# Set-up of two cross attentions made in the stages before them, expert loads inside a stage, and reordered projection jobs in a quantised layer

## The edit

The set-up of a cross attention becomes a class, `CrossSetup`. Its context products, masks and diagonal keys are made at the end of the stage before: in the last tiles of the chunk attention for layer 0, in the last steps of the causal attention for layer 1 (there the score mask too, while keys and values are finished at the start of the cross stage). The expert loads are issued by SyncE inside the second cross attention, and the block between the stages is gone. In the quantised layer the projection jobs start one tile later, ScalarE copies a job's result one tile after TensorE was given it, TensorE waits for the copy of the tile before instead of its own, the buffers of the normalisation are three instead of two, the constants are made between the first steps of the cross attention, and the splits and the rotary work on GpSimd move to other tiles. The queries and keys before rotation, the weight scratch of the quantised layer, the set-up's tiles and the scratch of the experts share one buffer.

```diff
@@ -115,6 +121,7 @@
         self.ident = self.sb(ctx, "ident", [P, P])
         self.neg_half = self.sb(ctx, "neg_half", [P, 1])
         self.wide_weights = self.sb(ctx, "wide_weights", [P, KD, NQ * HD])
+        self.shared = self.sb(ctx, "shared", [P, 4 * SEQ])
...
+                    if at(u2, TILES - 1):
+                        following.pe_context(pe)
...
+                        following.act_keys(act)
...
+                    if at(u2, TILES - 2):
+                        following.dve_context(dve)
+                    if at(u2, TILES - 1):
+                        following.dve_keys(dve)
...
+class CrossSetup:
...
+    def pe_context(self, pe):
+
+        nc, core, weights = self.core.nc, self.core, self.weights
+        self.wait_loaded(pe)
+        for h in range(KD):
+            for k in range(KD):
+                last = nc.tensor.matmul(core.ps_q[:, h * P:(h + 1) * P], weights.wk[:, k, h * P:(h + 1) * P], weights.ctx_tr[:, k, :],
+                                        start=(k == 0), stop=(k == KD - 1))
+        last.then_inc(self.ctx_proj, 1)
+        pe.wait_ge(self.ctx_twice, 1)
+        for b in range(BATCH):
+            for k in range(KD):
+                last = nc.tensor.matmul(core.ps_c[:, b * D:(b + 1) * D], self.ctx_tr_twice[:, k, b, :, :], weights.wv[:, k, :],
+                                        start=(k == 0), stop=(k == KD - 1))
+        last.then_inc(self.ctx_proj, 1)
+
+    def act_keys(self, act):
+        nc, core, weights = self.core.nc, self.core, self.weights
+        self.wait_loaded(act)
+        act.wait_ge(self.ctx_proj, 1)
+        for h in range(KD):
+            last = nc.scalar.activation(self.k_tr[:, h, :], core.ps_q[:, h * P:(h + 1) * P], ACT.Identity, bias=weights.bk[:, h:h + 1])
+        last.then_inc(self.k_copied, 1)
+
+    def dve_context(self, dve):
+        nc, weights = self.core.nc, self.weights
+        self.wait_loaded(dve)
+        nc.vector.tensor_copy(self.ctx_tr_twice, weights.ctx_tr[:].rearrange("p k (b c) -> p k b c", b=BATCH).unsqueeze(3)
+                              .to_broadcast([P, KD, BATCH, 2, CTX])).then_inc(self.ctx_twice, 1)
+        dve.wait_ge(self.masks_ready, 2)
+        nc.vector.tensor_tensor(self.quarter_mask, self.head_mask[:, 0:self.QUARTER], self.head_mask[:, self.QUARTER:HALF_HEADS],
+                                ALU.add).then_inc(self.quarter_ready, 1)
+
+    def dve_score_mask(self, dve):
+
+        nc, mask = self.core.nc, self.weights.mask
+        dve.wait_ge(self.core.consts_ready, 2)
+        nc.vector.tensor_scalar_mul(mask[:], mask[:], -1e9 / self.SCORE_SCALE).then_inc(self.mask_step, 1)
+        nc.vector.tensor_copy(self.ident_r[:], self.core.ident[:]).then_inc(self.mask_step, 1)
+        dve.wait_ge(self.mask_step, 2)
+        nc.vector.tensor_copy(self.mask_parts[:, 0], mask[:]).then_inc(self.mask_step, 1)
+        dve.wait_ge(self.mask_step, 3)
+        nc.vector.tensor_tensor(self.mask_parts[:, 1], mask[:], self.mask_parts[:, 0].bitcast(F32), ALU.subtract).then_inc(self.mask_scaled, 1)
+
+    def dve_keys(self, dve):
+        nc = self.core.nc
+        dve.wait_ge(self.quarter_ready, 1)
+        dve.wait_ge(self.k_copied, 1)
+        for b in range(BATCH):
+            for h in range(KD):
+                last = nc.vector.tensor_tensor(
+                    self.k_diag[:, b, h, :, :], self.k_tr[:, h, b * CTX:(b + 1) * CTX].unsqueeze(1).to_broadcast([P, self.QUARTER, CTX]),
+                    self.quarter_mask.unsqueeze(2).to_broadcast([P, self.QUARTER, CTX]), ALU.mult)
+        last.then_inc(self.keys_ready, 1)
+
+    def dve_values(self, dve):
+        nc, core, weights = self.core.nc, self.core, self.weights
+        dve.wait_ge(self.ctx_proj, 2)
+        for b in range(BATCH):
+            nc.vector.tensor_tensor(self.v_rows[:, b, :], core.ps_c[:, b * D:(b + 1) * D], weights.bv_row[:], ALU.add).then_inc(self.v_copied, 1)
+        dve.wait_ge(self.v_copied, BATCH)
+        for b in range(BATCH):
+            v = self.v_rows[:, b, :].rearrange("p (j i d) -> p j i d", i=2, d=DEPTH)
+            last = nc.vector.tensor_tensor(
+                self.v_pairs[:, b, :].rearrange("p (j i d) -> p j i d", i=2, d=DEPTH), v,
+                self.pair_mask.unsqueeze(1).unsqueeze(3).to_broadcast([P, HEADS // 2, 2, DEPTH]), ALU.mult)
+        last.then_inc(self.values_ready, 1)
...
-    def pe_begin(pe):
-        pe.wait_ge(loaded, 16 * LOADS)
-
-        for h in range(KD):
-            for k in range(KD):
-                last = nc.tensor.matmul(core.ps_q[:, h * P:(h + 1) * P], wk[:, k, h * P:(h + 1) * P], ctx_tr[:, k, :],
-                                        start=(k == 0), stop=(k == KD - 1))
-        last.then_inc(ctx_proj, 1)
-        pe.wait_ge(ctx_twice, 1)
-        for b in range(BATCH):
-            for k in range(KD):
-                last = nc.tensor.matmul(core.ps_c[:, b * D:(b + 1) * D], ctx_tr_twice[:, k, b, :, :], wv[:, k, :],
-                                        start=(k == 0), stop=(k == KD - 1))
-        last.then_inc(ctx_proj, 1)
-        pe.wait_ge(ctx_ready, 1)
-        if masked:
-            pe.wait_ge(mask_scaled, 1)
...
+            if u1 == 0:
+                pe.wait_ge(setup.keys_ready, 1)
+                if masked:
+                    pe.wait_ge(setup.mask_scaled, 1)
...
-def stage_cross_attention(core, layer, weights):
+def stage_cross_attention(core, layer, weights, setup, following):

     nc = core.nc
     with core.stage() as ctx:
-        cross = cross_attention(core, ctx, layer, weights)
+        cross = cross_attention(core, ctx, layer, weights, setup)
         with nc.Block() as block:
+
+            @block.sync
+            def _(sp):
+                following.load(sp)

             @block.gpsimd
             def _(pool):
-                cross.pool_begin(pool)
                 for step in range(CROSS_STEPS):
                     cross.pool_step(pool, step)

             @block.tensor
             def _(pe):
-                cross.pe_begin(pe)
                 for step in range(CROSS_STEPS):
                     cross.pe_step(pe, step)

             @block.scalar
             def _(act):
-                cross.act_begin(act)
                 for step in range(CROSS_STEPS):
                     cross.act_step(act, step)

             @block.vector
             def _(dve):
-                cross.dve_begin(dve)
+                setup.dve_keys(dve)
+                setup.dve_values(dve)
...
-    JOBS = {0: [("bias",), ("q", 0, 0)], 1: [("q", 0, 1)], 2: [("v", 0)], 3: [("k", 0, 0)], 4: [("k", 0, 1)], 5: [("v", 1)],
-            6: [("v", 2)], 7: [("v", 3)], 8: [("q", 1, 0)], 9: [("q", 1, 1)]}
+    JOBS = {1: [("bias",), ("q", 0, 0)], 2: [("q", 0, 1)], 3: [("v", 0)], 4: [("k", 0, 0)], 5: [("k", 0, 1)], 6: [("v", 1)],
+            7: [("v", 2)], 8: [("v", 3)], 9: [("q", 1, 0)], 10: [("q", 1, 1)]}
     PIECES = [("q", 0, 0), ("q", 0, 1), ("k", 0, 0), ("k", 0, 1), ("q", 1, 0), ("q", 1, 1)]
     FIRST_V = SEQ_TILES // 2
     V_SLOTS = SEQ_TILES + 2
     MASKED = -1e30
     SETUPS = 4
-    Q_SPLIT_AT, K_SPLIT_AT = 6, 12
-    POOL_TURNS = {2: ("q", 0), 3: ("q", 1), 5: ("q", 2), 7: ("q", 3), 8: ("k", 0), 10: ("k", 1), 11: ("k", 2), 13: ("k", 3)}
+    Q_SPLIT_AT, K_SPLIT_AT = 8, 13
+    POOL_TURNS = {4: ("q", 0), 5: ("q", 1), 6: ("q", 2), 8: ("q", 3), 9: ("k", 0), 10: ("k", 1), 11: ("k", 2), 13: ("k", 3)}
...
-        self.q_raw, self.q_swapped, self.k_raw, self.k_swapped = (sb(n, [P, SEQ]) for n in ("q_raw", "q_swapped", "k_raw", "k_swapped"))
+        self.q_raw, self.q_swapped, self.k_raw, self.k_swapped = (core.shared[:, i * SEQ:(i + 1) * SEQ] for i in range(4))
...
-        for job in self.JOBS.get(u, ()):
+
+        for job in self.JOBS.get(u - 1, ()):
...
+    DEEP = 3
...
                     for u in finished(g):
+                        i = u % DEEP
                         act.wait_ge(offset_ready, u + 1)
-                        nc.scalar.activation(x_nat[:, u, :], z[u % 2][:], ACT.Identity, bias=offset[u % 2][:, 0:1],
-                                             scale=rstd[u % 2][:, 0:1]).then_inc(rows_done, 1)
+                        nc.scalar.activation(x_nat[:, u, :], z[i][:], ACT.Identity, bias=offset[i][:, 0:1],
+                                             scale=rstd[i][:, 0:1]).then_inc(rows_done, 1)
+                        front.act_jobs(act, u)
                         act.wait_ge(xt_ready, u + 1)
                         nc.scalar.copy(x_tr[:, :, u * P:(u + 1) * P], ps_xt[u % 2]).then_inc(xt_copied, 1)
-                        front.act_jobs(act, u)
...
-                            pe.wait_ge(xt_copied, u + 1)
+                            pe.wait_ge(xt_copied, u)
                             front.pe_jobs(pe, u)
...
                 def residual_and_moments(u):
-                    i = u % 2
+                    i = u % DEEP
                     dve.wait_ge(y_ready, u + 1)
-                    need(dve, rows_done, u - 1)
```

(73 more changed lines are left out.)

162 lines of the change are left out of this document (81 added, 81 removed).

## What the kernel has to compute

```python
x = _layernorm(x + _L0_attn_ref(x, ...))            # chunk attention, 64 tokens a chunk
x = _layernorm(x + _L0_xattn_ref(x, ctx_1024, ...)) # cross attention, 16 heads of 16, 64 context rows
x = _layernorm(x + _L0_ffn_ref(x, ...))             # MXFP4 fake-quantised 256 x 256 layer
x = _layernorm(x + _L1_attn_ref(x, ...))            # causal attention, 16 heads, 4 KV heads, rotary
x = _layernorm(x + _L1_xattn_ref(x, ctx_1024, ctx_1024, mask, ...))
x = _layernorm(x + _L1_ffn_ref(x, ...))             # 8 experts, top 2

# cross attention (layer 1; layer 0 is alike, without the mask)
_k = _split_heads(k @ Wk + bk)                      # k and v are ctx_1024: 64 rows a batch
_v = _split_heads(v @ Wv + bv)
score = jnp.einsum('bhqd,bhkd->bhqk', _q, _k) / scale + mask * -1000000000.0
attn = jax.nn.softmax(score, axis=-1)
o = jnp.einsum('bhqk,bhkd->bhqd', attn, _v)
```

## The kernel as it stood

| | before |
|---|---|
| time, median of 3 runs | 1468.55 us (1465.97 to 1470.62) |
| the profiled execution | 1468.86 us, its span 1467.1 us |
| TensorE busy | 1229.9 us (84%) |
| VectorE busy | 775.5 us (53%) |
| ScalarE busy | 669.4 us (46%) |
| GpSimd busy | 587.5 us (40%) |
| DMA | 56.02 MB, mean 38 GB/s |
| mean granted TensorE clock | 0.914 of full speed |

### Its profile

One profiled execution on the slowest core, in us unless ns is written; L12 is line 12 of the kernel. 1 busy time (PEld: TensorE's weight loads), 2 busy tenths in 40 slices (PEclk: granted clock), 3 DMA queues, 4 the chain that ended last, 5 costly groups with the idle time before them and its releaser, 6 DMA issues. The chain is left out here.

```text
span 1467.1 us, 24264 instructions
## 1 busy us (share of the span) xinstructions
PE 1229.9 (84%) x7903; PEld 852.5 (58%) x7904; DVE 775.5 (53%) x1427; ACT 669.4 (46%) x1967; POOL 587.5 (40%) x664
## 2 busy tenths in 40 slices
PE   7888598565999999999899999984993369999970
PEld 4444376434666767776666777763773346666640
DVE  2588699644345555563455556643886712222215
ACT  2698266223556556665555656631662012222212
POOL 1254277356435223323543222000665335555535
PEclk9999699776799999999999999997996569999995
DMA  9000000000010010001100001009001001111105
GB/s 299 20 1 1 0 2 1 8 22 15 16 30 15 16 29 16 15 1 30 25 20 15 16 1 44 2 1 333 12 1 37 29 20 45 46 46 43 46 33 172
DMA packets 36135, 56.02 MB, mean 38 GB/s; under 512 B 6529, under 2 KB 27393, under 8 KB 36033
## 3 DMA queue, kind: packets, MB, share of 16 engines
q1 hardware_dynamic: 32288, 44.47, 10.2%
q0 software_dynamic: 3744, 10.23, 2.1%
HBM read 34.90 MB, written 9.31 MB: 30 GB/s over the span
## 5 line engine op out<-in xcount | busy, mean ns | idle before, releaser
L1934 DVE TENSOR_REDUCE ga_neg_top<-ps 128x1 f32<-128x128 f32 (+7 forms) x256 | 181.9, 752 | 191.6 <-PE ps L1712 191.2
L1820 ACT ACTIVATE ga_e<-ps,ga_neg_top 128x128 f32<-128x128 f32 (+7 forms) x256 | 188.4, 744 | 7.8 <-DVE ga_neg_top L1934 7.1
L1829 ACT COPY ga_e_tr<-ps 128x512 f32<-128x512 f32 (+3 forms) x192 | 92.2, 480 | 174.4 <-PE ps L1721 171.7
L1721 PE MATMUL ps<-ident,ga_e 128*128 128x128 f32 x1152 | 165.1, 279 | 0.8 <-DVE ga_e_tr L1942 0.8
L1737 PE MATMUL ps<-ga_e_tr,ga_v 128*64 128x256 f32 x1152 | 151.7, 391 | 4.1 <-ACT ga_att L1837 3.5
L2368 PE MATMUL ps<-ex_gate_up,ex_scratch 128*128 x312 | 142.8, 601 | 0.5 <-ACT ex_scratch L2401 0.5
L1721 PEld LDWEIGHTS ps<-ident,ga_e 128*128 128x128 f32 x1152 | 123.2, 142 | 28.0 <-ACT ga_e L1820 14.7
L1942 DVE COPY ga_e_tr<-ps 128x128 f32<-128x128 f32 (+3 forms) x192 | 105.8, 551 | 35.1 <-PE ps L1721 34.8
L1892 POOL TENSOR_TENSOR ga_q_lo<-ga_q_raw,ga_q_hi 128x1024 fp32r<-128x1024 f32 x15 | 35.6, 2370 | 176.0 <-ACT ga_q_hi L1810 176.0
L1737 PEld LDWEIGHTS ps<-ga_e_tr,ga_v 128*64 128x64 f32 x1152 | 72.4, 136 | 49.0 <-issue 22.5
L2423 DVE TENSOR_TENSOR ex_scratch<-ex_scratch,ps 128x512 f32<-128x512 f32 x39 | 26.8, 688 | 136.5 <-ACT ex_scratch L2396 136.5
(11 more groups left out here) (327 smaller groups left out, 2529.5 us busy)
## 6 DMA issues: line engine op xcount, KB each, us to landing
ga_q_swapped<-ga_q_raw SPq DMA_DIRECT2D x64, 128.0 KB, 2.4
ex_gate_up<-in_ex_gate_up SPq DMA_DIRECT2D x1, 8192.0 KB, 23.0
ex_down<-in_ex_down SPq DMA_DIRECT2D x1, 4096.0 KB, 35.6
x_tr<-in_x_tr SPq DMA_DIRECT2D x4, 512.0 KB, 8.2
x_nat<-in_x SPq DMA_DIRECT2D x1, 2048.0 KB, 11.7
ga_k_swapped<-ga_k_raw SPq DMA_DIRECT2D x16, 128.0 KB, 2.4
xn_rows<-x_tr SPq DMA_DIRECT2D x8, 256.0 KB, 2.1
x_tr<-choice_rows SPq DMA_DIRECT2D x8, 256.0 KB, 5.6
```

What stands on the lines that cost most here:

```text
L1721: last = nc.tensor.transpose(ps_tr[n % 2][:, (kb - k0) * P:(kb - k0 + 1) * P], e[half][t % 2][:, kb * P:(kb + 1) * P], core.ident[:])
L1820: nc.scalar.activation(e[half][t % 2][:, 0:blocks(t) * P], ps_scores(t, half), ACT.Exp, bias=neg_top[t % 2][:, half:half + 1], accum_out=s ...
L1829: nc.scalar.copy(e_tr[g % 2][:, k0:k1, half, t % 2 * P:(t % 2 + 1) * P], ps_tr[n % 2][:, 0:(k1 - k0) * P].rearrange("p (k t) -> p k t", t= ...
L1934: nc.vector.tensor_reduce(neg_top[t % 2][:, half:half + 1], ps_scores(t, half), AX.X, ALU.max, negate=True).then_inc(top_ready, 1)
```

## Timing with the edit

Change in run time: -2.6%.

The kernel takes 1429.99 us (median of 4 runs, 1428.61 to 1431.83) against 1467.84 us before (the median of four runs): a ratio of 0.9741, 95% interval 0.9722 to 0.9761. That is 37.9 us less, in the predicted range of 1424 to 1450 us, 7 us under the predicted 1437. The profiled execution took 1428.61 us, its span is 1426.9 us.

The account below looks back on a forecast made before the run. It took stage boundaries and chains between engines, with TensorE idle, to bound what the change touches. 8.6 + 8.9 + 4.5 + 15 - 5 = 32 us saved gave 1437 us, range 1424 to 1450.

Parts of the forecast that it names:

- The expert loads: Block loading expert weights before the second cross attention: issuing loads inside that stage cuts TensorE's 10.41 us idle by about 8.6 us.
- The second set-up: Start of the second cross attention: with keys and masks made earlier, the first query product starts at once, saving 8.9 us.
- The first set-up: Start of the first cross attention: 6.4 us go, constants between early softmax steps take some back, net 4.5 us saved.
- The quantised layer: Copying one tile later with three buffers overlaps projection and normalisation: 1.5 us for each of ten tiles, 15 us saved.
- The price in the tails: Moved products cost some 4 us in the causal stage's tail and about 1 us in the first stage.
- The other side: Later GpSimd rotary work delays statistics, layer loses 15 us; inserted set-up stalls tails by 17 us: 1478 us; slower, chance 0.02.

## Review

### Why the prediction was right, and which of its steps missed

**The main cause.** Half of the 37.9 us comes from the quantised layer, where ScalarE no longer waits for each projection job of the causal attention, and where TensorE's clock is higher. With the order of these jobs alone put back (their tiles, their copies, TensorE's wait and the rotary work), the kernel took 1449.05 us, so that the order is worth 19.1 us. Two things make it up, the clock and the overlap. Most of it can be had through the clock alone: with the old order and idle transposes filling TensorE's waits, the kernel took 1433.32 us, with no change in who waits for whom. That is 15.7 of the 19.1 us in times, and in the traces 11.3 of the 18.2 us by which the old order lengthens the layer (counted from its first transpose to the causal stage's first score product). In the old order TensorE idles 1.2 to 2 us after most jobs until ScalarE has written the next tile; its granted clock in the layer was 0.60 to 0.76 before, and a job of 16 products took up to 3.78 us, with ScalarE waiting for it. In the changed kernel the clock is 0.77 to 0.93, three of the four such jobs take 1.95 to 1.97 us, and ScalarE's waits for all jobs sum to 7.7 us instead of 36.0. The two parts can't be added: the filled kernel had a clock of 1.00 in the middle of the layer, higher than the changed one, so 15.7 us is what the clock can give to the old order, and not its exact share in the new one. Another kernel shows the overlap: with the new order kept and only the copies made at once, the clock over the layer was 0.85, as in the changed kernel (0.75 with the old order, 0.70 before), and the layer still took 87.6 us instead of 77.8 and the kernel 1436.75 us. So of the 19.1 us the late copy gives 6.8 at an equal clock, and the other 12.3 come from the rest of the new order, with which the clock rises. The other half of the 37.9 us is the 9.0 us of the block that issued the expert loads and the 9.7 us of the second cross attention's set-up, both read from the two traces and not tried alone.

**The expert loads: right.** I said that an idle time of 10.41 us would shrink to that of an ordinary boundary, 8.6 us less. From ScalarE's last copy to the next product it is 1.36 us instead of 10.37, 9.0 us less; SyncE still spends 8.70 us on the second load, inside the stage.

**The second set-up: right.** I said 8.9 us, by the start of the first query product. The first maximum comes 3.89 us after the stage's first product instead of 13.61, 9.7 us less.

**The first set-up: wrong.** I said that 6.4 us go at the first cross attention's start and that 4.5 us of them stay, since the constants would fill VectorE's idle time between the steps. The layer's first transpose came at 271.12 instead of 268.82, 2.3 us later. The step that failed was to take VectorE's time between the early steps as nearly free for the constants: they stood there ahead of the next tiles' maxima and subtractions, for which TensorE's next scores wait, while TensorE ran at the low clock (0.50 from 167 to 182 us). With the constants ahead of the steps again, the stretch from the stage's first product to the quantiser's first operation fell from 89.9 to 84.6 us and the kernel took 1424.97 us instead of 1429.99. With the set-up back in its stage too, that stretch was 92.0 us, the stage began 2.8 us earlier, and the kernel took 1428.38 us. So in times the set-up's move by itself is worth 3.4 us, and moving the constants between the steps cost 5.0. In single traces the set-up's move pays 7.4 us in the stage and gives 2.8 us back in the one before (I had said about 1), and the constants' move took 5.3 us; over the traces of all kernels with the same arrangement these read 5.2 to 7.4, 1.1 to 3.6 and 2.6 to 5.3 us. A part may be the clock: before, TensorE came out of the set-up's products at a clock of 1.00 (170 to 175 us) and the first query product took 1.16 us, where without them it took 2.04; this was not tried apart. One conversion shows part of what the constants cost between the steps: it took 1.94 us between the steps and 0.22 us ahead of them (below).

**The quantised layer: the mechanism partly, the size not.** I named ScalarE's wait for the projection and VectorE's wait for the tile, and estimated 1.5 us for each of ten tiles, 15 us. It was 23.4 us in the traces. The step that failed was to take TensorE's own time as fixed, into which part of the freed waits would turn. Its busy time in the layer fell by 15.4 us (63.7 to 48.3), as its products ran at the full clock for longer; with the old job order alone put back it is 60.7 us. The old order at a high clock is 84.7 us long and the new order, at a lower one, 77.8, so the overlap is worth some 7 us or more beside the clock, if the filling transposes themselves delayed nothing; the late copy alone gave 9.8 us in the traces at an equal clock. The third buffer, which I had named with the late copy, does not show in the times (1429.61 us with two). It is what removes VectorE's wait for the tile: 16.3 us in the layer before, 0.6 with three buffers and the old job order, a kernel that still took 1449.05 us. VectorE waited longer for TensorE's products instead (36.0 us, 27.9 before). So that wait, the second half of the chain that I had named, cost at most the 5.2 us by which this kernel's layer is shorter than the one before. In the traces the late copy gives 9.8 of the layer's 18.2 us, and the later start of the jobs with the rest of the new order 8.4.

**The price in the tails: wrong.** I charged 4 us to the causal stage's tail, by twice the 2.05 us of the first context products. The other half of them took 3.62 us before and not 2.05, so the sum was not that of the rows, and even so the charge was too high. The context products took 1.05 and 1.89 us in the tail and ran while VectorE normalised the last tile, in TensorE's idle time. The stage became 1.3 us shorter, as its last output products ran at the full clock this time (16 in 3.72 us, 15 in 5.09 us before); why the clock held there was not tried. These 5.3 us (4 us charged, 1.3 gained) and the layer's 8.4 us (15 forecast, 23.4 measured) are most of what the forecast fell short by, less the 5.8 us too much in the first cross attention and the stage before it (I had 3.5 us gained, it was 2.3 us lost). The traces differ by 40.2 us where I had said 32, the times by 37.9. The total came out near the forecast because the misses partly cancel, and that part is luck.

**The other side.** I named the later rotary work on GpSimd as the strongest way to a slower kernel. Waiting for GpSimd's offsets does now take 17.8 us of ScalarE's time in the layer (3.7 before), and the layer got shorter all the same.

**What stays open.** With only the job order put back, the layer took 96.0 us and not the 101.2 us of before. What remains different in the layer is the third buffer, and the clock stood at another level from batch to batch (0.82, 0.66, 0.81 and 0.69 against 0.70, 0.73, 0.76 and 0.60); which of them it is was not tried. Nor was the filler of idle transposes tried in the changed kernel, so whether its layer has more to gain from the clock is open. The loads and the second set-up were not put back alone; their 18.7 us are those of the traces. The kernel with the old job order still beats the one before by 18.8 us in times, but the two are not the same sum: in the traces it is 21.0 us shorter, of which 5.2 lie in the layer and 2.9 are lost elsewhere.

### What to carry to other kernels

Where TensorE waits a little for every tile, its clock is a term of the sum: price the products of such a stretch at both levels of the rows before pricing the overlap, and try a filler of idle transposes, which here showed what the clock was worth to the old order. Work that sits ahead of the first step of a pipeline may be cheaper there than between two steps: with the constants there, 4.7 us of VectorE's work, the first maximum came 6.18 us behind the stage's first product instead of 5.05, since most of it ran beside TensorE's own products. A block that only issues loads holds all engines as long as the issuing does (8.18 us of it, TensorE idle for 10.41); put the loads into the stage behind, where nobody waited for the 8.70 us.

### What the runs showed of the hardware

**The clock follows how busy TensorE is kept, and idle transposes can hold it.** With 12 transposes (1.47 us) in each wait the granted clock was 0.85 in the quantised layer's first batch and 1.00 from 289 to 334 us, where the same order of jobs without them had 0.82, then 0.66 over 32 us and 0.81 over the next 22; the kernel gained 15.7 us by doing more (1449.05 to 1433.32). The Trainium skill, page "TensorE: Matmul & The Clock Gate", section "What's actually happening", says that "the default state is throttled, and activity releases the throttle"; this case's traces agree, with the two levels in one and the same job: 3.49 us and 2.05 us.

**A short VectorE operation was held for the length of a GpSimd one.** Timeline of the changed kernel in the third step of the first cross attention; the same conversion took 0.22 us at 173.44 in the kernel that makes the constants ahead of the steps, while GpSimd was idle.

```profile
181.70 1.90 POOL L818 TENSOR_TENSOR xa_e<-xa_e,xa_recip 128x1024 f32<-128x1024 f32 x1 [13.83 <-DVE xa_recip L938]
181.75 1.94 DVE L1361 CAST ga_ident<-ident 128x128 bf16<-128x128 f32 x1
```

It ends with GpSimd's, at 183.7 and 183.6 us. The Trainium skill, page "SBUF — State Buffer", section "SBUF: two separate sides", calls the port pair that the two engines share an exclusive lock, held for the whole instruction by whichever starts first of a GpSimd operation and a VectorE operation that runs in a 2-port mode or has two SBUF inputs. The durations here agree, 1.94 us against 0.22; that this conversion runs in such a mode is not shown by a run.
